# Mamba's groups overlapped, B and C as one block of 128 rows, and attention's output product put off to the next tile

### What is the reference?

```python
def _mamba2(x, in_proj_w, conv_w, conv_b, dt_bias, A_log, D_param, norm_w, out_proj_w):
    zxbcdt = jnp.einsum('bld,ed->ble', x, in_proj_w)
    z = zxbcdt[..., :D_INNER]                          # 512
    xBC = zxbcdt[..., D_INNER:D_INNER + CONV_DIM]      # 512 + 64 (B) + 64 (C)
    dt = jax.nn.softplus(zxbcdt[..., D_INNER + CONV_DIM:] + dt_bias)   # 8 heads
    xp = jnp.pad(xBC, ((0, 0), (D_CONV - 1, 0), (0, 0)))
    xBC = _silu(sum((conv_w[:, k] * xp[:, k:k + L, :] for k in range(D_CONV))) + conv_b)
    # xs, Bm, Cm = split(xBC);  h = exp(dt*A) * h + (dt * xs) B^T;  y = h C   (scan over L)
    y = y + D_param * xs
    y = y * _silu(z)
    y = y * lax.rsqrt(jnp.mean(y * y, -1, keepdims=True) + EPS) * norm_w
    return jnp.einsum('ble,de->bld', y, out_proj_w)
# block 1: x += _layernorm(x) through: r = r + mamba2(ln1(r)); r = r + mlp(ln2(r))   (mlp 256-1024-256, gelu)
# block 2: x += cross attention of _layernorm(x), 16 heads of 16, masked softmax over the context, then Wo
# block 3: x += sum over the top 3 of 12 experts of weight * (gelu(h @ Wup + bup) @ Wdown + bdown)
```

### What does the change do?

In Mamba B and C become one block of 128 rows (block 4) in the x products, their eviction and the convolution. Their SiLU is two operations, one of which writes C's half from partitions 64 to 127 to partitions 0 to 63 of a block of its own. The loops over groups are unrolled. The norm, the turn and the time-step product of group g+1 are issued within group g, since they read HR of group g+1 only; the x products have banks 0, 2, 3, 4, 5 of their own, and the output projection is kept in `zs` instead of `nrm`. In attention the product with Wo of a tile is issued four steps later, two norms (the next group's and the gate's rows) go from VectorE to ScalarE as `Identity` with scale and bias, and the gate's steps move by one.

```diff
-    XB = IB + 2
+    XB = IB + 1
+        XBANK = (0, 2, 3, 4, 5)
...
     @block.vector, Mamba
-                    dve.wait_ge(S["nT_ps"], KB * g + 1)
-                    dve.wait_ge(S["h_done"], TG * g + 1)
-                    for j in range(TG):
-                        ins = TS(nrm[:, j, :], HR[:, ds(i, 1), :].squeeze(1), mean[:, ds(i, 1)], rstd[:, ds(i, 1)], ALU.subtract, ALU.mult)
-                        ...
-                    for k in range(KB):
-                        TS(nT[:, k, :], bank(k), col("ln1w", k), col("ln1b", k), ALU.mult, ALU.add).then_inc(S["nT_ready"], 1)
+            def row_norm(g, j):
+                i = TG * g + j
+                if j == 0:
+                    dve.wait_ge(S["nT_ps"], KB * g + 1)
+                ins = TS(nrm[:, j, :], HR[:, i, :], mean[:, i:i + 1], rstd[:, i:i + 1], ALU.subtract, ALU.mult)
+                c(ins) if j < TG - 1 else ins.then_inc(S["n_ready"], 1)
+            def row_turned(g):
+                for k in range(KB):
+                    dve.wait_ge(S["nT_ps"], KB * g + k + 1 + 1)
+                    TS(nT[:, k, :], bank(2 + k), col("ln1w", k), col("ln1b", k), ALU.mult, ALU.add).then_inc(S["nT_ready"], 1)
+            def dt_raw(g):
+                dve.wait_ge(S["dt_ps"], g + 1 + 1)
+                ...
...
-                                ins = STT(xbc[0:pp, k, :], pre[0:pp, k, w:w + GW], tap(k, w), xbc[0:pp, k, :], ALU.mult, ALU.add)
+                            ins = STT(xbc[:, k, :], pre[:, k, w:w + GW], tap(k, w), xbc[:, k, :], ALU.mult, ALU.add)
-                    convolve((4, 5))
+                convolve((4,))
...
                 for j in range(TG):
                     if j + 1 < TG:
                         before(j + 1)
+                        if g + 1 < NG:
+                            row_norm(g + 1, j)
+                            if j == TG - 2:
+                                row_norm(g + 1, TG - 1)
                     main(j)
+                if g + 1 < NG:
+                    row_turned(g + 1)
                 dve.wait_ge(S["ss_ready"], TG * g + TG + 1)
                 TS(sv[:, :], ss[:, :], 1.0 / DI, EPS, ALU.mult, ALU.add).then_inc(S["rms_var"], 1)
+                if g + 1 < NG:
+                    dt_raw(g + 1)
                 dve.wait_ge(S["rms_std"], g + 1 + 1)
...
-                        STT(hr, nrm[:, j, :], srs[:, j:j + 1], hr, ALU.mult, ALU.add).then_inc(S["h_done"], 1)
+                    STT(HR[:, i, :], zs[:, j, 0:D], srs[:, j:j + 1], HR[:, i, :], ALU.mult, ALU.add).then_inc(S["h_done"], 1)
...
     @block.scalar, Mamba
+                act.wait_ge(S["h_done"], TG * g + 1)
                 def channels(k):
-                    A(xbc[0:pp, k, :], xbc[0:pp, k, :], ACT.Silu, bias=...).then_inc(S["x_act"], 1)
+                    if k < IB:
+                        A(xbc[:, k, :], xbc[:, k, :], ACT.Silu, bias=bias).then_inc(S["x_act"], 1)
+                    else:
+                        A(xbc[0:NS, XB, :], xbc[NS:P, k, :], ACT.Silu, bias=bias[NS:P]).then_inc(S["x_act"], 1)
+                        A(xbc[0:NS, k, :], xbc[0:NS, k, :], ACT.Silu, bias=bias[0:NS]).then_inc(S["x_act"], 1)
...
     @block.tensor, Mamba
+            def row_turn(g):
+                pe.wait_ge(S["n_ready"], g + 1 + 1)
+                if g > 0:
+                    pe.wait_ge(S["e_ready"], TG * g + 1)
+                ...
+            def time_steps(g):
+                pe.wait_ge(S["nT_ready"], KB * g + KB + 1)
+                pe.wait_ge(S["y1_ready"], TG * g + 1)
+                ...
                 for m in range(XB):
-                    if m >= 4:
-                        pe.wait_ge(S["x_ev"], XB * g + m - 3 + 1)
-                        ins = mm(ps[0:w, m % 4, :], win[:, k, c0:c0 + w], nT[:, k, :], start=(k == 0), stop=(k == KB - 1))
+                        ins = mm(bank(XBANK[m]), win[:, k, c0:c0 + P], nT[:, k, :], start=(k == 0), stop=(k == KB - 1))
...
                     if j > 0:
                         out_project(j - 1)
+                if g + 1 < NG:
+                    row_turn(g + 1)
                 out_turn(TG - 1)
+                if g + 1 < NG:
+                    time_steps(g + 1)
                 out_project(TG - 1)
...
     @block.vector, attention
-                    if following is not None and u in (1, 2):
-                        att_norm(following, 2 * u - 2)
-                        att_norm(following, 2 * u - 1)
-                        if u == 0:
-                            gate_rows(gated)
+                        if u == 0:
+                            gate_shift(gated)
-                    if u % 4 == 3 and u > 4:
-                        att_output(g, u // 4 - 1)
+                    if u % 4 == 1 and u > 8:
+                        att_output(g, u // 4 - 2)
+                    if u == 15:
+                        att_output(g, TG - 2)
+            def gate_shift(gg):
+                ...
+                STT(gnb, gmean, -1.0, grstd, ALU.mult, ALU.mult).then_inc(S["d_nb"], 1)
     @block.scalar, attention
+            def gate_rows(gg):
+                act.wait_ge(S["d_nb"], gg + 1 + 1)
+                for j in range(TG):
+                    ins = A(rowx[:, j, 0:D], X[:, TG * gg + j, :], ACT.Identity, bias=gnb[:, j:j + 1], scale=grstd[:, j:j + 1])
+                ins.then_inc(S["d_n"], 1)
+            def att_norm(g, j):
+                ...
+                ins = A(nrm[:, j, :], X[:, i, :], ACT.Identity, bias=anb[:, i:i + 1], scale=rstd[:, i:i + 1])
+                    if u == 1 and gated is not None:
+                        gate_rows(gated)
+                    if u in (2, 3) and following is not None:
+                        att_norm(following, 2 * u - 4)
+                        att_norm(following, 2 * u - 3)
     @block.tensor, attention
-                    if u % 4 == 2 and u > 4:
-                        att_output(g, u // 4 - 1)
+                    if u % 4 == 1 and u > 8:
+                        att_output(g, u // 4 - 2)
+                    if u == 15:
+                        att_output(g, TG - 2)
-                    if following is not None and u == 4:
-                        att_turn(following, 0, gated)
-                    if following is not None and u == 8:
-                        att_turn(following, 1, gated)
+                    if following is not None and u in (6, 7):
+                        att_turn(following, u - 6)
```

More of the change, by code:

```diff
@@ new lines, in dt_raw @@
+            def dt_raw(g):
+                dve.wait_ge(S["dt_ps"], g + 1 + 1)
+                c(TT(sm["raw"], bank(7).rearrange("p (j h) -> p j h", j=TG)[:, :, P - NH:P],
+                     rowv[:, RO["dtb"]:RO["dtb"] + NH].unsqueeze(1).to_broadcast([P, TG, NH]), ALU.add))
+                f()
+                STT(sm["abs"], sm["raw"], -1.0, sm["raw"], ALU.mult, ALU.max).then_inc(S["dt_abs"], 1)
+            c(dve.memset(pre[:, :, 0:TAPS - 1], 0.0))
+            for j in range(TG):
+                row_norm(0, j)
@@ new lines, in _, with convolve, before, weights @@
+            row_turned(0)
+            dt_raw(0)
+            for g in range(NG):
+                b = g // GPB
+                if g % GPB == 0:
+                    dve.memset(state[0:NS, :], 0.0).then_inc(S["state_ready"], 1)
+                def convolve(blocks):
+                    for k in blocks:
+                        dve.wait_ge(S["x_ev"], XB * g + k + 1 + 1)
+                    for w in range(TAPS - 1):
+                        for k in blocks:
+                            ins = STT(xbc[:, k, :], pre[:, k, w:w + GW], tap(k, w), xbc[:, k, :], ALU.mult, ALU.add)
+                            c(ins) if w < TAPS - 2 else ins.then_inc(S["conv_done"], 1)
+                        f()
+                dve.wait_ge(S["dt_e"], g + 1 + 1)
+                TS(sm["w"], sm["e"], 1.0, None, ALU.add).then_inc(S["dt_w"], 1)
+                dve.wait_ge(S["dt_w"], g + 1 + 1)
+                c(TS(sm["wm"], sm["w"], -1.0, None, ALU.add))
+                f()
+                c(TS(sm["eq"], sm["wm"], 0.0, None, ALU.is_equal))
+                f()
+                c(TT(sm["den"], sm["wm"], sm["eq"], ALU.add))
+                f()
+                c(dve.reciprocal(sm["q"], sm["den"]))
+                f()
+                c(TT(sm["q"], sm["q"], sm["e"], ALU.mult))
+                c(TT(sm["eq"], sm["eq"], sm["e"], ALU.mult))
+                f()
+                convolve((0,))
+                convolve((1,))
+                dve.wait_ge(S["dt_lw"], g + 1 + 1)
+                c(TT(sm["q"], sm["q"], sm["lw"], ALU.mult))
+                f()
+                c(TT(sm["q"], sm["q"], sm["eq"], ALU.add))
+                f()
+                c(STT(sm["dt"], sm["raw"], 0.0, sm["q"], ALU.max, ALU.add))
+                f()
+                c(TT(sm["a"], sm["dt"], aneg[:, :].unsqueeze(1).to_broadcast([P, TG, NH]), ALU.mult))
+                f()
+                TS(sm["a"], sm["a"], -104.0, None, ALU.max).then_inc(S["a_ready"], 1)
+                convolve((2, 3))
```

(168 more changed lines are left out.)

181 lines of the change are left out of this document (47 added, 134 removed).

### Where does the old version spend its time?

One profiled execution on the slowest core, in us unless ns is written; L12 is line 12 of the kernel. 1 busy time (PEld: TensorE's weight loads), 2 busy tenths in 40 slices (PEclk: granted clock), 3 DMA queues, 4 the chain that ended last, 5 costly groups with the idle time before them and its releaser, 6 DMA issues.

```text
span 1152.8 us, 18765 instructions
## 1 busy us (share of the span) xinstructions
PE 994.2 (86%) x5692; PEld 771.3 (67%) x5693; DVE 541.8 (47%) x1289; ACT 430.7 (37%) x892; POOL 332.7 (29%) x272
## 2 busy tenths in 40 slices
PE   0887897888977999697888889889999999999995
PEld 0445454454553666476667678788888889889995
DVE  6664765666754332586768874611111111111111
ACT  1432623525222222254444445433443344334442
POOL 1151250431600111253374745432221222122221
PEclk9988898898998999899999999999999999999998
DMA  9999800000000000000020422464444453644221
GB/s 328 300 277 275 227 0 0 0 0 0 0 0 1 0 0 1 1 1 20 1 76 1 145 92 81 136 206 122 111 116 108 115 140 96 177 114 111 42 37 23
DMA packets 82727, 100.36 MB, mean 87 GB/s; under 512 B 7040, under 2 KB 76160, under 8 KB 82688
## 3 DMA queue, kind: packets, MB, share of 16 engines
q1 hardware_dynamic: 72464, 86.05, 25.6%
q0 software_dynamic: 10224, 13.83, 6.7%
HBM read 53.92 MB, written 45.94 MB: 87 GB/s over the span
## 4 chain that ended last, share of the span: by engine, by line
PE 55%; DVE 19%; DMA 10%; issue 9%; ACT 2%; POOL 2%; DVEq 1%; POOLq 0%; SPq 0%; ACTq 0%
PE ps L1712 12%; PE ps L1701 10%; DMA out_x<-scr 8%; PE ps L1553 5%; PE ps L1561 5%; DVE reg L479 5%; PE ps L1660 3%; DVE scr L784 2%; PE ps L1509 2%; PE ps L1494 2%; DMA scr<-slots 2%; PE ps L1650 2%; PE ps L1472 1%; PE ps L1427 1%; PE ps L1485 1%
## 5 line engine op out<-in xcount | busy, mean ns | idle before, releaser
L1227 ACT ACTIVATE reg<-ps,bup 128x128 f32<-128x128 f32 x440 | 161.5, 368 | 251.3 <-PE ps L1701 221.9
L1712 PE MATMUL ps<-r,reg 128*128 128x256 f32 x880 | 209.1, 380 | 1.6 <-DVE scr L833 1.5
L1701 PEld LDWEIGHTS ps<-scr,r 128*128 128x128 f32 x1760 | 205.0, 192 | 6.8 <-issue 4.1
L1701 PE MATMUL ps<-scr,r 128*128 128x128 f32 x1760 | 206.4, 275 | 2.5 <-issue 2.5
L1373 POOL DMA_INDIRECT out_x<-scr x55 | 86.3, 1568 | 327.0 <-DVE scr L833 223.7
L1712 PEld LDWEIGHTS ps<-r,reg 128*128 128x128 f32 x880 | 158.6, 190 | 20.0 <-DVE scr L833 2.8
L813 DVE COPY scr<-ps 128x256 f32<-128x256 f32 x56 | 23.8, 425 | 199.9 <-PE ps L1691 199.9
L1327 POOL TENSOR_TENSOR scr<-scr,smx 128x616 f32<-128x616 f32 x64 | 78.9, 1233 | 105.2 <-DVE smx L789 104.8
L1660 PE MATMUL ps<-reg,scr 128*128 128x128 f32 x640 | 86.5, 286 | 9.0 <-DVE scr L797 8.0
L1660 PEld LDWEIGHTS ps<-reg,scr 128*128 128x128 f32 x640 | 81.0, 201 | 13.0 <-issue 7.7
L830 DVE TENSOR_TENSOR scr<-ps,bdn 128x256 f32<-128x256 f32 x55 | 23.4, 425 | 113.1 <-POOLq L1378 72.5
(11 more groups left out here) (247 smaller groups left out, 1398.4 us busy)
## 6 DMA issues: line engine op xcount, KB each, us to landing
slots<-scr SPq DMA_DIRECT2D x12, 2421.0 KB, 26.6
r<-in_Wup SPq DMA_DIRECT2D x16, 1024.0 KB, 5.8
r<-in_Wdown SPq DMA_DIRECT2D x16, 1024.0 KB, 8.5
scr<-slots SPq DMA_DIRECT2D x56, 134.5 KB, 2.1
X<-in_x SPq DMA_DIRECT2D x4, 512.0 KB, 6.2
out_x<-X SPq DMA_DIRECT2D x4, 512.0 KB, 3.0
bdn<-in_bdown SPq DMA_DIRECT2D x16, 128.0 KB, 8.1
ctxR<-in_ctxR SPq DMA_DIRECT2D x1, 1280.0 KB, 9.2
```

What stands on the lines that cost most here:

```text
L1227: A(eT[:, m, :], bank(2 + m % 4, TW), ACT.Gelu, bias=bup[s][:, m:m + 1]).then_inc(S["d_gel"], 1)
L1701: ins = mm(bank(2 + m % 4, TW), wup[s][:, c, m * P:(m + 1) * P], xT[:, c, :], start=(c == 0), stop=(c == KB - 1))
L1712: ins = mm(ps[:, 6 + r, 0:D], eT[:, m, r * P:(r + 1) * P], wdn[s][:, m, :], start=(m == 0), stop=(m == HB - 1))
```

### How long did it take before?

| | |
|---|---|
| median of 3 runs | 1155.71 us |
| profiled execution, its own time | 1154.6 us |
| span in the profile | 1152.8 us |
| PE busy | 994.2 us (86%) |
| PEld busy | 771.3 us (67%) |
| DVE busy | 541.8 us (47%) |
| ACT busy | 430.7 us (37%) |
| POOL busy | 332.7 us (29%) |

### What was expected?

TensorE is busiest, but Mamba was taken as bound by a serial chain over several engines. Gains of 16.5 + 8 + 7 us, less about 3 for norms, give 28 us: 1155.7 becomes about 1127 us, range 1112 to 1143.

### What happened to the run time?

Run time went down by 3.5%.

The kernel after takes 1115.58 us (median of 4 runs, 1112.79 to 1115.84) against 1156.77 us for the kernel before in the same runs. The ratio is 0.9649, with a 95% interval of 0.9611 to 0.9686: faster by 41 us, where 28 were predicted; the time is inside the predicted range.

The account below looks back on a forecast made before the run.

Parts of the forecast that it names:

- The mechanism that was named: Mamba's group handovers: next group's norm and turn run inside the tile loop without h_done, shortening a serial chain; 16.5 us.
- The handover: Between Mamba's groups: x products begin some 7.5 us after the last turn instead of 12.2; 5.5 us off each of three.
- The removed order: Mamba's handover: norm and turn leave the serial chain, so x products begin after some 7.5 us instead of 12.2.
- a faster clock for the first x block alone: Mamba's handover: TensorE idles less beforehand, so the slow first x block may come about 1 us sooner.
- B and C as one block: Mamba's convolution: three operations fewer per group, about 2 us of the chain; 8 us over four groups.
- The norms inside the tile loop: Mamba's tile loop: norms now sit between VectorE's operations and cost about 3 us.
- Attention: Attention stage: norms and gate's rows leave VectorE for ScalarE, output product asked for when its input is long there; 7 us.
- half of TensorE's wait for VectorE's score evictions: Attention: TensorE waits 14.6 us for these evictions, its largest wait there; half of it taken as gain, 7 us.
- The slower way that was named: Attention: ScalarE's norms and later output delay turned weights half a microsecond in 64 steps, 32 us; near 1160; over 1% slower 0.02.

### Why was the prediction right, and which of its terms were off?

The kernel went from 1156.8 to 1115.6 us, 41 us less where 28 were predicted, inside the range of 1112 to 1143. The mechanism that was named came, and it was worth more than forecast; a smaller part of the gain was not foreseen, and one term has its size by luck. The main cause is the handover between Mamba's groups: the norm, turn and time-step product of a group now run while the group before is finished. From the last gated tile to the next group's first convolution the trace shows 17.4, 18.0 and 17.0 us before and 9.2 three times after, 24.8 us of the 41.9 by which the spans differ. With this handover alone put back the kernel took 1130.3 us, 15 us more (17 by the ratios), each handover 17 us again, and Mamba ended 21.7 us later (316.7 us instead of 295.0).

- **The handover, predicted as 5.5 us each.** It was 8.3. The removed order was sized well; the term that was too small is TensorE's clock in the time-step product. The prediction had 0.6 us of turning, a wait of 1, time steps of 3.8 and a projection of 2.0 between the last tile's turn and the x products, some 7.5 us; the trace shows 5.0, with a wait of 0.75, time steps of 2.05 and a projection of 1.9. It expected a faster clock for the first x block alone, about 1 us, and that came (2.0 us after its start instead of 3.2). In the kernel before TensorE is without work for most of 5 us ahead of these products (only turns of about 1 us run between 104.4 and 109.7), and the granted clock over them is 0.57; in the kernel after the longest such wait is 0.75 us, the granted clock is 1.00, and 16 products take 2.05 us instead of 3.78. By the Trainium skill, "TensorE: Matmul & The Clock Gate", section "What's actually happening", the array's clock passes a gate that lets 4 or 8 of 8 pulses through by how busy TensorE has been; the two durations, a factor of 1.84 apart where the two levels are 2 apart, agree. That it is the clock and not the order is shown by filling: with four products that nobody reads in TensorE's idle time of each handover, the kernel before fell from 1155.05 to 1148.3 us and its time steps to 2.05 us; the same products in the kernel with the handover put back brought 1130.3 to 1124.3 us and each handover from some 17 to 14.1 us. So about 2.8 us of each are the clock, and 4.9 the removed order, which the prediction had as 4.7. The other 0.6 is the difference between the kernel before (17.5 us in the mean) and the new loops and banks with the serial handover (16.9), and was not taken apart.
- **B and C as one block, predicted as 2 us per group.** It was 1.3: 5.3 us in all by the traces, and with two blocks again the first convolution to the last SiLU took 17.9 us instead of 16.7; the kernel took 1120.4 us, 4.8 more (6.8 by the ratios, with an uncertainty of some 6). The three operations are gone as predicted (from 51.21 us ten took 8.59 us before, from 49.28 us seven take 6.62 after, 2.0 less). But before, C's convolution still ran under B's SiLU; now both SiLUs, 0.72 us each, start when the single block is done, and the second gives 0.7 us back.
- **The norms inside the tile loop, predicted to cost 3 us.** From the first to the last gated tile a group takes 23.6 us with them and 22.7 without (the last group, or any group of the kernel with the handover put back): 0.9 us three times, 2.7.
- **Attention, predicted as 7 us.** It was 7.0 by the traces (245.3 to 238.3 us), and that the size came out is luck: the prediction took half of TensorE's wait for VectorE's score evictions, and this wait grew from 14.6 to 19.0 us. The gain belongs to attention's new order: with attention as it was the stage took 245.0 us and the kernel 1120.8. That relieving VectorE carries it was right as far as it was tested: with the norms back on VectorE and the output product still put off attention took 246.5 us and the kernel 1120.1, so the later output product alone brings nothing. The moved norms without it were not tried. Other waits moved: those for the context's normalisation shrank (8.0 and 4.2 us before, 1.1 and 3.7 after), the gate's 4.4 us wait for the output went away, and a wait of 4.2 us for the gate's positions came. In all TensorE's time without work fell by 2.7 us only (41.1 to 38.4). The other 4.3 us are as many products taking 199.9 us instead of 204.2, at a mean granted clock of 0.95 instead of 0.94.
- **Not foreseen.** Group 0's first convolution starts 1.8 us earlier: the clearing of the state and a wait no longer stand ahead of the first norm (the norm starts at 28.94 instead of 30.32), and the first x block is evicted 2.5 us after its products start instead of 3.1. And from the last SiLU to the first gated tile the groups take 61.3 us in all instead of 65.7. By the traces up to 2.7 us of this come from a wait that the change loosened: the turns of tile 0's x blocks waited for the SiLUs of B and C and no longer do, so they run ahead of the last SiLU, and the product of B and C follows it by 0.1 us in each group instead of 0.65, 0.62, 1.08 and 0.88. The rest fits the clock (in group 1 the granted clock of this segment is 0.89 after and 0.70 before). Neither was undone by itself. With the serial handover but the new loops and the loosened wait this segment took 61.9 us, so it doesn't need the overlap.

The sum by the traces is 24.8 + 5.3 + 1.8 + 4.5 - 1.6 = 34.8 us in Mamba (the last term is the norms' 2.7 less 1.1 that group 0 gained in its tile loop), 7.0 in attention, and 0.1 elsewhere. The slower way that was named, attention held up by ScalarE's norms and the later product, didn't come: with both, attention is shorter.

### What carries over to other kernels?

Where TensorE waits in a serial chain, price its next products twice: at the durations of the rows, and at those that the same form has where the granted clock is 1.00. Closing the gap brings the difference on top of the gap itself, here 2.8 us beside 4.9 in each handover. When two blocks become one, look at what ran under the second of them: its consumer now waits for the whole. And a large named wait may stay when the engine behind it is relieved. Here it grew, the smaller waits around it shrank, and most of the gain was the same products taking less time, so look at a stage's busy time beside its waits, and test a relief by undoing one move at a time.

### What did the runs show of the hardware?

Adding work to TensorE made a kernel faster: four discarded products per handover, and one ahead of the first group's time steps, took 6.7 us off the kernel before (5.7 by the ratio, 3.5 to 7.7). The gain doesn't simply add up. Attention began 12.7 us earlier there, and then the same instructions of attention ran for 249.6 us instead of 245.3, at a mean granted clock of 0.93 instead of 0.94. These are the two lines, of the kernel before:

```profile
464.80:710.10 245.30, 204.21 (x1498) 166.21 (x1499) 177.56 (x389) 105.63 (x176) 123.75 (x115) 0.94 0.13 44
```

and of the kernel before with the discarded products:

```profile
452.10:701.70 249.60, 208.21 (x1499) 169.77 (x1500) 177.70 (x389) 105.58 (x176) 123.62 (x115) 0.93 0.13 43
```

TensorE is busy 4.0 us longer with the same work there, nearly all of the 4.3. So where the low clock falls moves with the stages ahead of it, and a comparison of whole times carries some 4 us of it in this kernel; stages have to be compared in the trace.

VectorE's convolution operations take 0.76 us each alone, and three times as long where GpSimd runs its 128x1024 products: two of these products take 4.74 us from 123.26 us on in the kernel before, and the two convolution operations that start under them, at 123.86 and 126.28, take 2.39 and 2.27 us. With the one ahead of them they are three in 5.36 us, and three in 5.35 in the kernel after. The convolution of B and C comes later in both, so the one-block change doesn't meet it. The Trainium skill, "GPSIMD Engine Reference", section "Specifications", says that GpSimd's interfaces to SBUF are shared with VectorE and that an operation of VectorE with two SBUF inputs contends for them; the convolution has two, and these durations agree.
